# Expert routing: the mask of chosen experts by replacing the eight largest logits and comparing

**Trace summary.** One profiled execution on the slowest core, in us unless ns is written; L12 is line 12 of the kernel. 1 busy time (PEld: TensorE's weight loads), 2 busy tenths in 40 slices (PEclk: granted clock), 3 DMA queues, 4 the chain that ended last, 5 costly groups with the idle time before them and its releaser, 6 DMA issues. The chain is left out here.

```text
span 3108.0 us, 48876 instructions
## 1 busy us (share of the span) xinstructions
PE 2442.8 (79%) x13688; PEld 1435.8 (46%) x13688; DVE 2216.7 (71%) x3855; ACT 1184.2 (38%) x2079; POOL 1561.0 (50%) x2146
## 2 busy tenths in 40 slices
PE   7887699999999999788886877776467774878644
PEld 4554244334344444266654655554244542755322
DVE  5777688778878788246652999999959996224535
ACT  2332166666666666545552222222111110431113
POOL 6777233334334334333330586888706775247762
PEclk9988699999999999889997998988578887989777
DMA  4554623333333333132225011111023323974215
GB/s 133 182 168 150 159 81 108 98 95 108 93 107 105 91 112 88 37 96 81 81 73 205 14 41 41 40 41 47 21 78 124 92 74 92 348 233 143 59 40 163
DMA packets 294292, 321.81 MB, mean 104 GB/s; under 512 B 56675, under 2 KB 242009, under 8 KB 292054
## 3 DMA queue, kind: packets, MB, share of 16 engines
q1 hardware_dynamic: 272854, 285.47, 29.7%
q0 software_dynamic: 21248, 33.95, 3.6%
HBM read 220.37 MB, written 122.69 MB: 110 GB/s over the span
## 5 line engine op out<-in xcount | busy, mean ns | idle before, releaser
L788 DVE TENSOR_REDUCE att_neg<-att_ps_ring 128x1 f32<-128x512 f32 (+3 forms) x1216 | 745.8, 656 | 187.9 <-PE att_ps_ring L690 151.6
L757 ACT ACTIVATE att_probs<-att_ps_t 128x1024 f32<-128x1024 f32 (+3 forms) x768 | 582.2, 808 | 367.0 <-PE att_ps_t L707 362.2
L687 PE MATMUL att_ps_ring<-att_K,att_Q 96*128 96x512 bf16 (+3 forms) x1536 | 453.1, 337 | 32.9 <-DMA att_V<-v_aug 30.0
L707 PE MATMUL att_ps_t<-att_Q,att_K 99*128 99x512 bf16 (+3 forms) x1536 | 357.6, 328 | 21.3 <-issue 14.0
L721 PE MATMUL att_ps_o<-att_probs,att_V 128*32 128x512 f32 (+3 forms) x3072 | 330.7, 503 | 1.7 <-POOL att_probs L664 1.0
L663 POOL TENSOR_TENSOR att_beat<-att_idle 128x1 f32<-128x1 f32 x512 | 99.7, 195 | 407.5 <-ACT att_probs L757 406.8
L687 PEld LDWEIGHTS att_ps_ring<-att_K,att_Q 96*128 96x128 bf16 x1536 | 145.8, 98 | 338.0 <-DVE att_neg L788 228.4
L1309 POOL TENSOR_TENSOR ax_pv<-ax_v,ax_pr 128x2048 f32<-128x2048 f32 x60 | 221.0, 3683 | 15.4 <-DVE ax_o L1576 13.2
L1794 POOL DMA_INDIRECT slots_x<-rt_to_send,rt_to_slot x160 | 185.9, 1162 | 50.2 <-issue 50.2
L664 POOL TENSOR_SCALAR_AFFINE_SELECT att_probs<-att_probs 128x256 f32<-128x256 f32 x512 | 207.9, 406 | 0.2
L690 PE MATMUL att_ps_ring<-att_mask_q,att_identb 128*128 128x128 bf16 x1024 | 204.5, 225 | 0.0
(11 more groups left out here) (249 smaller groups left out, 4708.8 us busy)
## 6 DMA issues: line engine op xcount, KB each, us to landing
q_parts<-qkv_parts SPq DMA_DIRECT2D x64, 384.0 KB, 3.7
att_Q<-q_parts SPq DMA_DIRECT2D x192, 128.0 KB, 2.7
att_K<-q_parts SPq DMA_DIRECT2D x192, 128.0 KB, 2.7
v_aug<-qkv_va SPq DMA_DIRECT2D x16, 1024.0 KB, 6.6
att_V<-v_aug SPq DMA_DIRECT2D x32, 512.0 KB, 4.6
att_inv_wide<-inv_d SPq DMA_DIRECT2D x32, 512.0 KB
ex_wgu<-fn_expert_gate_up_w_dram SPq DMA_DIRECT2D x64, 256.0 KB, 3.9
qkv_xin<-in_L_attn_x_dram SPq DMA_DIRECT2D x16, 512.0 KB, 6.6
```

The costliest lines, as they stand in the source:

```text
L687: mm = pe.matmul(bank[:, at * w:(at + 1) * w], Q[s.slot][0:KROWS, j, i * P:(i + 1) * P], K[s.slot][0:KROWS, j, HALF * c:HALF * c + w], sta ...
L707: mm = pe.matmul(ps_t[:, hp, x, 0:w], K[s.slot][0:KROWS + SPLITS, j, kt * P:(kt + 1) * P], Q[s.slot][0:KROWS + SPLITS, j, q0:q0 + w], star ...
L757: act.activation(probs[:, a % BUFS, 2 * hp:2 * hp + 2, 0:w], ps_t[:, hp, :, 0:w], ACT.Exp, scale=SCALE).then_inc(exp_done, 1)
L788: dve.tensor_reduce(neg[:, c, :].rearrange("p (j i) -> p j i", i=KT)[:, heads.start:heads.stop, i], bank[:, 0:len(heads) * w].rearrange("p ...
```

**Timings so far.**

- median of 3 runs: 3108.18 us (3107.16 to 3108.78)
- the profiled execution: time, span: 3109.46 us, 3108.0 us
- granted TensorE clock, mean: 0.883 of full speed
- busy: TensorE, VectorE, ScalarE, GpSimd: 2442.8, 2216.7, 1184.2, 1561.0 us
- in 2340 to 2600 us (260 us of routing): TensorE, VectorE, GpSimd: 198.85, 237.46, 195.21 us
- in 2600 to 2640 us (the end of routing): TensorE, VectorE, GpSimd: 9.25, 17.77, 19.34 us

**Task.**

```python
logits = x @ gate_w
probs = jax.nn.softmax(logits.astype(jnp.float32), axis=-1)
w, idx = jax.lax.top_k(probs, TOP_K)
w = (w / jnp.sum(w, axis=-1, keepdims=True)).astype(x.dtype)
e_flat = idx.reshape(-1)
...
onehot = jax.nn.one_hot(e_flat, E, dtype=jnp.int32)
pos = jnp.take_along_axis(jnp.cumsum(onehot, axis=0) - 1, e_flat[:, None], axis=1)[:, 0]
slot = jnp.minimum(pos, CAPACITY)
buf = jnp.zeros((E, CAPACITY + 1, H), x.dtype).at[e_flat, slot].set(x[tok])
```

**Change tried.** The mask no longer comes from a sum over the one-hot tile. The eight largest logits are replaced in a copy of the logits by a mark, -3e38, and two comparisons of the copy against half the mark write the mask, once in f32 and once in bf16. They come before the one-hot tile, which is still made for the slots. The semaphore counts that TensorE and ScalarE wait for are adapted.

```diff
@@ -1669,6 +1669,7 @@
         picked = m.sb("picked", [P, JK, E])
+        marked = m.sb("marked", [P, JT, E])
         chosen_f = m.sb("chosen_f", [P, JT, E])
...
-        TOP, INDEX, INDEX_F, ONEHOT, CHOSEN_F, SHIFT, CHOSEN = range(1, 8)
+        TOP, INDEX, MARKED, CHOSEN_F, CHOSEN_B, INDEX_F, ONEHOT, CHOSEN = range(1, 9)
+        MARK = -3e38
...
-                at_least(pe, route, CHOSEN * (s.n - 1) + INDEX)
+                at_least(pe, route, CHOSEN * (s.n - 1) + MARKED)
...
             def places(s):
-                pe.wait_ge(route, CHOSEN * (s.n + 1))
+                pe.wait_ge(route, CHOSEN * s.n + CHOSEN_B)
...
             def exp(s):
-                act.wait_ge(route, CHOSEN * s.n + SHIFT)
+                act.wait_ge(route, CHOSEN * (s.n + 1))
...
-                    act.wait_ge(route, CHOSEN * s.n + INDEX)
+                    act.wait_ge(route, CHOSEN * s.n + MARKED)
...
                 for j in range(JT):
                     op = dve.max_index(idx[:, j, :], top[:, j, :], ps_g[:, j, 0:E])
                 op.then_inc(route, 1)
-                dve.wait_ge(route, r + INDEX)
+                for j in range(JT):
+                    op = dve.match_replace(marked[:, j, :], top[:, j, :], ps_g[:, j, 0:E], MARK)
+                op.then_inc(route, 1)
+                dve.wait_ge(route, r + MARKED)
+                dve.tensor_scalar(chosen_f[:, :, :], marked[:, :, :], MARK / 2, None, ALU.is_lt).then_inc(route, 1)
+                dve.tensor_scalar(chosen[:, :, :], marked[:, :, :], MARK / 2, None, ALU.is_lt).then_inc(route, 1)
                 dve.tensor_copy(idx_f[:, :], idx[:, :, :].rearrange("p j k -> p (j k)")).then_inc(route, 1)
                 dve.wait_ge(route, r + INDEX_F)
                 dve.tensor_tensor(onehot[s.slot][:, :, :], expert[:, :].unsqueeze(1).to_broadcast([P, JK, E]),
                                   idx_f[:, :].unsqueeze(2).to_broadcast([P, JK, E]), ALU.is_equal).then_inc(route, 1)
-                dve.wait_ge(route, r + ONEHOT)
-                dve.tensor_reduce(chosen_f[:, :, :], onehot[s.slot][:, :, :].rearrange("p (j k) e -> p j e k", k=TOPK), AX.X, ALU.add).then_inc(route, 1)
                 at_least(dve, ex_done, s.n)
                 dve.tensor_tensor(shift[:, :, :], top[:, :, :], top[:, :, 0:1].to_broadcast([P, JT, TOPK]), ALU.subtract).then_inc(route, 1)
-                dve.wait_ge(route, r + CHOSEN_F)
-                dve.tensor_copy(chosen[:, :, :], chosen_f[:, :, :]).then_inc(route, 1)
```

**Outcome.** The kernel needs nearly the same time, 0.19% less.

| | before | after |
|---|---|---|
| median of 20 runs each (of the kernel before, the three known ones and 17 more) | 3109.57 us (3104.66 to 3120.70) | 3104.92 us (3099.11 to 3109.86) |
| ratio after to before | | 0.9981, 95% interval 0.9974 to 0.9989 |
| span of the profiled execution | 3108.0 us | 3104.4 us |
| VectorE busy over the span | 2216.7 us | 2171.4 us |

The kernel is faster by 5.9 us (0.9981 of 3109.57), with an interval of 3.4 to 8.1 us; the two medians differ by 4.65 us. VectorE lost 45.3 us of busy time, and about an eighth of that came through.

What follows compares the result with a forecast made beforehand. GpSimd's sends were taken to end routing: sends 3.8 us earlier, 4 us given back in them against some 3 us in the tail, net about 3 us gained. Forecast 3105 us, 8 in 10 between 3099 and 3110.

Steps and rivals of the forecast that it cites:

- GpSimd ends the stage: Routing stage: GpSimd's sends end it, so only VectorE time before the first send counts; otherwise 3075 us, called unlikely.
- GpSimd's tail: After the sends, from 2599 us: about 40 us, in which VectorE's wide operations now cost GpSimd some 3 us.
- The saving of VectorE time per half: Routing stage, VectorE: sum and cast removed, replaces and comparisons added, about 2.4 us a half, 38 us in all.
- The four replace operations: Added on VectorE in each half: estimated like the index searches, 223 ns each, 0.2 us apart, 0.8 us in all.
- The two comparisons: Added on VectorE in each half: an estimated 0.3 us each, taken from the cast.
- half 0's saving: First half of routing: lost, because VectorE then waits for TensorE's counts anyway (it waited 1.53 us).
- Half 1's saving: Second half of routing: cut to the 1.36 us that TensorE had waited before the down projection.
- Half 2's saving: Third half of routing, before the first send: gives its full 2.4 us.
- the sends were put 3.8 us sooner: Start of GpSimd's sends: about 3.8 us earlier, from the gains of halves 1 and 2.
- given back in the sends: GpSimd's sends: about four more wide two-input VectorE operations fall into them, 4 x 1.05 = 4 us.
- the feared way to a slower kernel: GpSimd's sends: 26 or so new comparisons stretch issues by up to 0.3 us each, 8 us: 3113 us; slower 0.08.
- No change: Whole kernel: same time given a chance of 0.68, against faster 0.24 and slower 0.08.

**Why the prediction was right in its mechanism and half the size.**

The main cause of the measured gain of 5.9 us (ratio 0.9981, 0.9974 to 0.9989) is that GpSimd's first send of tokens starts sooner, by 6.70 us in the profiles, because VectorE makes the slots of the first three halves sooner and TensorE no longer loses its clock behind a wait for VectorE (2.79 us of the 6.70). The routing stage takes the tokens in 16 halves, and GpSimd sends the first of them once the slots of half 1 are stored. GpSimd's chain of sends sets the end of the routing stage, not VectorE, although VectorE is the busier engine. With as much VectorE time as the change saves put back in halves 0 to 2 alone, the sends opened at 66.96 us after the stage's start (66.48 before the change, 59.78 after it) and the kernel's ratio to the one before was 0.9998 (0.9989 to 1.0008). With the same put back in the 13 other halves, the sends opened at 59.78 us and the ratio was 0.9989 (0.9979 to 0.9999). The two intervals overlap, so it is the times in the profiles that tell the two kernels apart.

- That GpSimd ends the stage, so that most of VectorE's saving is lost, was right. With 36 us of VectorE work put back in the 13 late halves the stage grew by 4.7 us, of which 2.64 us are GpSimd's tail and 2.06 us lie within the scatter of the sends, and VectorE was done 21 us before GpSimd.
- The saving of VectorE time per half was put at 2.4 us; it was 2.75 us. The forecast's own terms, 3.67 and 0.30 us saved against 0.8 and 0.6 us added, give 2.57 us and not 2.4. The four replace operations were priced rightly (0.8 us with their loads). The two comparisons were put at 0.3 us each, but in the first three halves they start 0.2 us apart, which is the rest.
- That half 0's saving is lost was right: from VectorE's first search in the logits to its first count took 12.32 us before and 12.72 us after, as VectorE waits for TensorE's counts there (1.53 and 2.06 us).
- Half 1's saving was put at 1.36 us, the wait of TensorE ahead of the shared expert's down projection. This is the step that failed: it gave 3.9 us. The projection started 1.15 us sooner, counted from the stage's start, and took 7.12 us instead of 9.91, as TensorE ran at full clock through it and no longer at half. The prediction took the 9.91 us as fixed. With VectorE's saving taken back in half 1 alone the wait came back and the projection took 8.58 us; with it taken back in half 2 alone there was no wait and it took 7.12 us.
- Half 2's saving was said to come through in full, and it did: 2.76 us from the projection's end to the fetch that opens the sends, and 2.85 us came back when the same time was put back in that half alone.
- So the sends were put 3.8 us sooner, and they came 6.70 us sooner. The three stretches add up: 1.15 + 2.79 + 2.76 = 6.70.
- Some 4 us were to be given back in the sends, since four more of VectorE's wide two-input operations were to fall into them and each lengthen one of GpSimd's DMA issues by 1.05 us. The sends grew by 1.24 us. Lengthened issues rose from 24 to 26, not by four, at 1.2 us each on average, and the 160 issues from 185.9 to 188.0 us in all; 1.0 us of these 2.1 was made up by shorter waits at the ends of the halves.
- GpSimd's tail, from the end of the sends to its last instruction, was to get about 3 us shorter; it got 2.33 us shorter. It took 39.44 us before and 39.75 us with the work put back in the late halves, when VectorE was still at work in it, and 37.1 to 37.4 us in the four other kernels, in which it was not.
- That the new comparisons would lengthen the issues was the feared way to a slower kernel. None of it shows: an issue beside both comparisons took 0.97 us (2356.27, comparisons at 2356.52 and 2356.73). It went the other way: in five halves the first comparison took 0.45 to 0.55 us instead of 0.29, and each time it ended 0.12 or 0.13 us behind an issue. VectorE, done 64 us before GpSimd, had that time to spare.

In sum the stage was to gain 3 us and gained 7.79 us in the profiles, and the runs of the whole kernel show 3.4 to 8.1 us. No change lay nearest in the forecast and a gain was given a chance of a quarter. That the median of 3104.92 us lies on the forecast of 3105 us is luck: with more runs the median of the kernel before rose from 3108.18 to 3109.57 us, and the gain was larger than forecast. Two things are open. Sends took 258.3 to 262.8 us over the six profiles (the kernel before, the changed one, and four with VectorE time put back), with no order that the placing of VectorE's work explains; the wait from the last issue of one half to the first of the next was 4.4 to 8.5 us. And the profiled kernel gave back 4.2 us in stages that the change does not touch, which no run told from scatter.

**What to carry to other kernels.**

An engine that is busy for nine tenths of a stage need not end it: look for the chain that is still running when the busy engine has written its last result, and then ask which of the savings lie ahead of that chain's first link. Here those of three of 16 halves did, and the first of the three was lost in a wait for another engine. And a wait that is taken away from TensorE may be worth more than its length: look at the granted clock of what ran behind the wait before taking that duration as fixed.

**What the runs showed of the hardware.**

A short wait cost TensorE its clock. After 4 us in which it was busy for 2.00 us and idle for the last 1.36 to 1.45 us, the next 4 us ran at a granted clock of 0.50 (before, and with work put back in halves 0 to 2) or 0.64 (in half 1 alone); after 4 us with 3.21 us busy it stayed at 1.00. The fall began within the 4 us ahead, which had 0.85, 0.87 and 0.94 on average. The same 32 multiplications took 9.91, 10.01 and 8.58 us in the first case and 7.12 us, three times, in the second.

The sum over the one-hot tile took 3.67 us for 2048 elements a partition, and the sum of as many elements in order 2.29 us (2286 ns), so reading every 64th element cost 0.67 ns more each. The sum put back in the experiments read 1536 elements in the same way in 2.78 us, so the 512 elements between the two cost about 1.7 ns each. The Trainium skill, "Vector Engine (DVE) Microarchitecture Reference", section "Measured stream behaviour on trn2", puts 1.73 ns a column on one of two sources that hops by 4 KiB at each element, against 1.05 with all in order. The traces agree in the difference, though the hop here is 64 elements (256 B) and the operation has one source: 1.79 and 1.12 ns (3667 and 2286 ns over 2048).

An indirect DMA issue that begins while one of VectorE's wide operations with two inputs runs ends a fixed time behind it. In the kernel before, an issue at 2458.48 took 2.02 us and ended 0.84 us after the multiplication that ran from 2457.37 to 2459.66; in the kernel after, one at 2380.71 ended 0.85 us after the one from 2379.59 to 2381.88. All 24 lengthened issues of the kernel before and all 26 of the kernel after end 0.84 to 0.96 us behind such an operation of 2.29 us. So the price depends on where in the operation the issue begins: instead of 0.97 us the issues took 1.87 to 3.04 us. Only the five issues that began within 0.02 us of such an operation's start, all in the kernel before, took their usual 0.97 to 1.04 us. An issue beside the sum that follows, with one input, took 0.97 us (2460.81).

In the other order VectorE was not held up: the multiplication at 2457.37 began 0.28 us into an issue (2457.09, 1.08 us) and took its usual 2.29 us. The Trainium skill, "SBUF — State Buffer", section "SBUF: two separate sides", says that a VectorE operation with two inputs in SBUF and a GpSimd instruction that reads SBUF lock each other out of a shared port, and that the one that starts first keeps it for its whole length. The traces agree for an issue that begins second, with the numbers above, and not for a two-input operation that begins second: none of the 36 in the two kernels that began 0.06 to 0.79 us into an issue took longer than 2.3 us.
